# One cast of all positions, written-out gathers and stores issued by SyncE in the last stage of a state-space and expert layer

### Which function is being tuned?

```python
x = L0_attn_x                       # (8, 1024, 256)
xn = _layernorm(x, axis=-1)
x = x + _L0_attn_ref(xn, ...) + _L0_ffn_ref(xn, ...)

# _L0_attn_ref: rmsnorm, 256 -> 512 projection, causal 4-tap convolution, then for each of 512 channels
hc = jnp.einsum('bdr,drs->bds', hc, A) + u_t[:, :, None] * Bv[None]   # 16 states a channel
y = jnp.einsum('bds,ds->bd', hc, Cv)
return y @ Wout + b_out + res

# _L0_ffn_ref: 2 of 16 routed experts for each token, and 2 shared ones
topk_vals, topk_idx = jax.lax.top_k(s, TOP_K)
xe = jnp.einsum('bsd,eod->bseo', u, Wr) + br
routed = jnp.einsum('bse,bseo->bso', g_topk, xe)
return u + routed + shared
```

### What does the change do?

The positions of all tiles are cast by one GpSimd instruction before the first gather, into a buffer of 2 x 64 columns. GpSimd's gathers are written out for the 64 tiles instead of standing in a loop of four. VectorE's gate copy is dropped: the multiply-add takes the gate from PG at an address from a register. The stores of the output are issued by SyncE, ahead of the load of `partial` into the same buffer number, instead of by ScalarE.

```diff
@@ -1513,8 +1513,7 @@
             return ctx.enter_context(nc.semaphore(name))
 
         NBUF = 4
-        pos = sb("pos3", [P, NBUF, TOPK], U32)
-        gv = sb("gv", [P, 2, TOPK])
+        pos = sb("pos3", [P, TOPK, T], U32)
         G = sb("G3", [P, NBUF, TOPK, D])
         WO = sb("WO", [P, KI, D])
         ident = sb("ident3", [P, P])
@@ -1531,7 +1530,7 @@
         s_YTf = sem("p3_YT_of_first_steps")
         s_psO = sem("p3_projected")
         s_O = sem("p3_summed")
-        s_add = sem("p3_gates_staged_then_sums")
+        s_add = sem("p3_sums")
         s_pos = sem("p3_positions_staged")
         s_G = [sem(f"p3_results_gathered{n}") for n in range(NBUF)]
         s_R = [sem(f"p3_partial_loaded{n}") for n in range(NBUF)]
@@ -1563,29 +1562,42 @@
                         sp.dma_start(dst, src).then_inc(s_R[q], 16)
                 else:
                     sp.dma_start(R[:, q, :], steps(partial, q)).then_inc(s_R[q], 16)
-            with sp.Fori(1, NT // NBUF) as p:
+            def store(i, q):
+                wait_apart(sp, s_O, i + 1, s_passed)
+                if isinstance(i, int) and i < 2:
+                    for dst, src in first_steps(out.tensor, i, O[:, q, :]):
+                        sp.dma_start(dst, src).then_inc(s_out[q], 16)
+                else:
+                    sp.dma_start(steps(out.tensor, i), O[:, q, :]).then_inc(s_out[q], 16)
+
+            def turn(p):
                 for q in range(NBUF):
                     i = NBUF * p + q
-                    wait_apart(sp, s_O, i - NBUF + 1, s_passed)
+                    store(i - NBUF, q)
                     sp.dma_start(R[:, q, :], steps(partial, i)).then_inc(s_R[q], 16)
+
+            turn(1)
+            with sp.Fori(2, NT // NBUF) as p:
+                turn(p)
+            for q in range(NBUF):
+                store(NT - NBUF + q, q)
+            for q in range(NBUF):
+                sp.wait_ge(s_out[q], 16 * (NT // NBUF) + extra(q))
 
         @block.gpsimd
         def _(pool):
             def gather(i, r):
                 if not isinstance(i, int) or i >= NBUF:
                     pool.wait_ge(s_O, i - NBUF + 1)
-                nc.gpsimd.tensor_copy(pos[:, r, :], PG[:, 0, :, at(i)].rearrange("p k a -> p (k a)")).then_inc(s_pos, 1)
-                wait_apart(pool, s_pos, i + 1, s_passed)
                 for k in range(TOPK):
                     nc.gpsimd.indirect_dma_start(
                         out=G[:, r, k, :], out_offset=None, in_=results[:, :],
-                        in_offset=bass.IndirectOffsetOnAxis(ap=pos[:, r, k:k + 1], axis=0)).then_inc(s_G[r], 16)
-
-            for r in range(NBUF):
-                gather(r, r)
-            with pool.Fori(1, NT // NBUF) as p:
-                for r in range(NBUF):
-                    gather(NBUF * p + r, r)
+                        in_offset=bass.IndirectOffsetOnAxis(ap=pos[:, k, i:i + 1], axis=0)).then_inc(s_G[r], 16)
+
+            nc.gpsimd.tensor_copy(pos[:], PG[:, 0, :, :]).then_inc(s_pos, 1)
+            wait_apart(pool, s_pos, 1, s_passed)
+            for i in range(NT):
+                gather(i, i % NBUF)
 
         @block.tensor
         def _(pe):
@@ -1645,15 +1657,6 @@
                 nc.scalar.activation(Y[:, q, :].rearrange("p (e d) -> p e d", e=2), row.rearrange("p e a d -> p (e a) d"),
                                      ACT.Copy).then_inc(s_Y, 1)
 
-            def store(i, q):
-                act.wait_ge(s_O, i + 1)
-                if isinstance(i, int) and i < 2:
-                    for dst, src in first_steps(out_of, i, O[:, q, :]):
-                        act.dma_start(dst, src).then_inc(s_out[q], 16)
-                else:
-                    act.dma_start(steps(out_of, i), O[:, q, :]).then_inc(s_out[q], 16)
-
-            out_of = out.tensor
             stage(0, 0)
             stage(1, 1)
             def step(p):
@@ -1661,22 +1664,14 @@
                     if not isinstance(p, int) or p > 0 or q >= 2:
                         copy(NBUF * p + q, q % 2)
                     stage(NBUF * p + q + 2, q % 2)
-                    if not isinstance(p, int) or p > 0:
-                        store(NBUF * p + q - NBUF, q)
 
             step(0)
-            step(1)
-            with act.Fori(2, NT // NBUF - 1) as p:
+            with act.Fori(1, NT // NBUF - 1) as p:
                 step(p)
             for q in range(NBUF):
                 copy(NT - NBUF + q, q % 2)
                 if q < 2:
                     stage(NT - NBUF + q + 2, q)
-                store(NT - 2 * NBUF + q, q)
-            for q in range(NBUF):
-                store(NT - NBUF + q, q)
-            for q in range(NBUF):
-                act.wait_ge(s_out[q], 16 * (NT // NBUF) + extra(q))
 
         @block.vector
         def _(dve):
@@ -1685,12 +1680,11 @@
                 dve.wait_ge(s_R[q], 16 * n + 16 + extra(q))
                 if not isinstance(n, int):
                     dve.wait_ge(s_out[q], 16 * n + extra(q))
-                nc.vector.tensor_copy(gv[:, q % 2, :], PG[:, 1, :, at(i)].rearrange("p k a -> p (k a)")).then_inc(s_add, 1)
                 nc.vector.tensor_tensor(O[:, q, :], psO[q % 2][:, 0:D], R[:, q, :], ALU.add).then_inc(s_add, 1)
                 dve.wait_ge(s_G[q], 32 * n + 32)
                 for k in range(TOPK):
-                    dve.wait_ge(s_add, 3 * i + k + 2)
-                    nc.vector.scalar_tensor_tensor(O[:, q, :], G[:, q, k, :], gv[:, q % 2, k:k + 1], O[:, q, :],
+                    dve.wait_ge(s_add, 2 * i + k + 1)
+                    nc.vector.scalar_tensor_tensor(O[:, q, :], G[:, q, k, :], PG[:, 1, k, at(i)], O[:, q, :],
                                                    ALU.mult, ALU.add).then_inc(s_add if k == 0 else s_O, 1)
             def first(i):
```

### What does the profiler show before the change?

How to read it: one execution, slowest core, us unless ns; L and a number is a source line. 1 busy time by engine, 2 the same in 40 slices (tenths; PEclk the granted TensorE clock), 3 DMA queues, 4 the chain that set the end, 5 groups by cost and what they waited for, 6 DMA issues and landing times. The chain is left out here.

```text
span 1421.4 us, 32393 instructions
## 1 busy us (share of the span) xinstructions
PE 1099.7 (77%) x7724; PEld 781.5 (55%) x7725; DVE 732.8 (52%) x2797; ACT 471.0 (33%) x1569; POOL 595.7 (42%) x925
## 2 busy tenths in 40 slices
PE   5788878788870599899899997367777777877775
PEld 2444444444430477777677676356666665755554
DVE  4666666666652675665666575022333334444443
ACT  2443444444430123223222222222222221555552
POOL 4656666666555222312311322342222220666665
PEclk9988998988875799999999999688888888999998
DMA  4222222222221554444444455434444442555554
GB/s 151 84 83 80 89 89 76 86 89 78 85 82 54 191 174 131 160 165 136 148 164 152 140 172 167 90 101 108 116 105 116 104 119 72 165 160 161 159 161 136
DMA packets 186391, 173.93 MB, mean 122 GB/s; under 512 B 81670, under 2 KB 156839, under 8 KB 186024
## 3 DMA queue, kind: packets, MB, share of 16 engines
q1 hardware_dynamic: 163066, 125.11, 29.7%
q0 software_dynamic: 12288, 33.57, 7.4%
q10 hardware_dynamic: 10990, 14.69, 2.9%
HBM read 92.54 MB, written 80.74 MB: 122 GB/s over the span
## 5 line engine op out<-in xcount | busy, mean ns | idle before, releaser
L1058 PE MATMUL psYE<-W,XTE 128*128 x576 | 161.9, 404 | 9.4 <-issue 2.6
L1612 PE MATMUL psO<-WO,YT 128*128 128x256 f32 x512 | 127.9, 393 | 49.8 <-DVE O L1693 49.8
L456 PE MATMUL psU<-WIN,XT 128*128 128x512 f32 x256 | 164.7, 780 | 0.0
L1580 POOL DMA_INDIRECT G<-results,pos x128 | 124.8, 975 | 73.6 <-POOL pos L1577 51.1
L1441 PE MATMUL psM<-TM,US 128*128 128x160 f32 x512 | 96.7, 341 | 72.2 <-ACT YL L1360 57.5
L1296 POOL COPY US<-U 128x512 f32 (+1 forms) x64 | 68.0, 1067 | 192.5 <-PE psM L1441 192.3
L291 POOL DMA_INDIRECT rows<-XN,posu x128 | 128.0, 1000 | 46.8 <-issue 36.0
L888 POOL TENSOR_TENSOR DT<-XR,own 128x512 f32<-128x512 f32 x80 | 84.5, 1056 | 138.5 <-ACT XR L924 138.5
L1612 PEld LDWEIGHTS psO<-WO,YT 128*128 128x128 f32 x512 | 93.6, 193 | 73.1 <-issue 60.3
L1441 PEld LDWEIGHTS psM<-TM,US 128*128 128x128 f32 x512 | 84.5, 219 | 74.4 <-issue 74.4
L1416 DVE TENSOR_TENSOR U<-psC,YL 128x512 f32 (+1 forms) x64 | 63.8, 1039 | 119.4 <-PE psC L1474 119.3
(11 more groups left out here) (197 smaller groups left out, 2230.0 us busy)
## 6 DMA issues: line engine op xcount, KB each, us to landing
XE<-rows SPq DMA_DIRECT2D x144, 128.0 KB, 2.0
results<-YE SPq DMA_DIRECT2D x144, 128.0 KB, 1.9
DL<-stash_d SPq DMA_DIRECT2D x64, 256.0 KB, 2.8
stash_d<-Dsq SPq DMA_DIRECT2D x48, 256.0 KB, 2.1
X<-in_x SPq DMA_DIRECT2D x64, 128.0 KB, 2.1
partial<-acc SPq DMA_DIRECT2D x64, 128.0 KB, 2.2
TM<-responses SPq DMA_DIRECT2D x128, 64.0 KB, 2.8
R<-partial SPq DMA_DIRECT2D x62, 128.0 KB, 2.9
```

What stands on the lines that cost most here:

```text
L456: last = nc.tensor.matmul(psU[q][:], XT[:, q, k, :], WIN[:, k, :], start=(k == 0), stop=(k == KD - 1))
L1058: last = nc.tensor.matmul(psY[q][:], XTE[:, q, k, :], W[:, k, bass.ds(col, D)], start=(k == 0), stop=(k == KD - 1))
L1580: nc.gpsimd.indirect_dma_start(out=G[:, r, k, :], out_offset=None, in_=results[:, :], in_offset=bass.IndirectOffsetOnAxis(ap=pos[:, r, k:k ...
L1612: last = nc.tensor.matmul(psO[q][:, 0:D], YT[:, q, j, :], WO[:, j, :], start=(j == 0), stop=(j == KI - 1))
```

### How long did it take before?

| | us |
|---|---|
| median of 3 runs | 1419.94 (1418.76 to 1420.49) |
| the profiled execution | 1423.25 |
| its span in the profile | 1421.4 |
| busy in the span: PE, DVE, POOL, ACT | 1099.7, 732.8, 595.7, 471.0 |
| `phase3`'s gathers (POOL, L1580), 128 of them | 124.8, 975 ns each |
| `phase3`'s additions of gathered rows (DVE, L1693), 128 of them | 62.1, 485 ns each |

### What did the forecast say?

The prediction took the GpSimd gather queue to bound the last stage, with the other engines waiting for it. From 1420 us it took 42 us for cast and wait and added 2 us for stutters: 1380 us, between 1372 and 1397.

### Did it help?

Run time went down by 3.1%.

The kernel with the change takes 1376.39 us (median of 4 runs, 1369.47 to 1382.89); the kernel before takes 1420.22 us (4 runs, 1418.76 to 1423.09). The ratio is 0.969, 95% interval [0.965, 0.9729]: about 44 us faster. Every ratio here is of runs in the chip's faster state; one of 13 later runs of the kernel before, at 1438.58 us, was in the slower one.

A forecast was written before the change was run, and what follows sets the result against it.

The forecast's parts named there:

- A tile is the cast, 0.81 us, 0.97, 0.30 and 0.96 us, and will be two gathers with 0.30 us before each, 2.54 us: GpSimd's turn in the last stage: 3.25 us a tile falls to 2.54 us, taking 0.71 us from each tile.
- The fifth gather pair waits for the first sum, so only 59 of 64 tiles gain, 42 us: Start of the last stage: that wait leaves about 59 tiles gaining 0.71 us each, 42 us.
- TensorE needs 2.17 us a tile, so it doesn't become the bound: Last stage: TensorE's transposes follow each other at 2.17 us a tile, leaving 0.37 us to spare below 2.54 us.
- 2 us for stutters: Last stage: 2 us added, since TensorE and GpSimd are then near each other and more traffic is squeezed in.
- SyncE's two transfers a tile are covered by the four buffers: Last stage: SyncE issues two transfers a tile instead of one; four buffers, over 10 us, cover that.
- Nothing counted for the gate copy and the stores: Gate copy leaves VectorE, which was waiting anyway; stores leave ScalarE, which isn't the bound; nothing counted for both.
- The other side: gathers written out 64 times stall while their instructions are fetched, 1425 us: GpSimd fetching straight code: 0.8 us stall a tile, more than the 0.71 us saved, 1425 us; chance of slower 0.04.

### Why was the prediction right, and which step of it missed?

The main cause. The last stage was, and is, bound by GpSimd's issuing of the gathers, and the change took out of each tile a small cast of positions (0.20 us) and the wait for its result. First to last gather took 209.3 us before and 164.1 us after; those 45.2 us are the kernel's 44 us. It was shown from both sides. With only GpSimd's part of the change the kernel ran at 0.9694 of the time before, [0.9659, 0.9729], as with the whole of it (0.969). With that part undone and the rest kept, the stage took 223.3 us where it had been 217.1 us, nothing gained.

The prediction was 1380 us, between 1372 and 1397 us; measured were 1376.39 us. Net of stutters it took 40 us off the last stage, and 44.8 us went. Step by step:

- *A tile is the cast, 0.81 us, 0.97, 0.30 and 0.96 us, and will be two gathers with 0.30 us before each, 2.54 us.* Right: 2.53 us. That the 0.81 us were a wait for the result was then only read from the row; with the cast made one tile ahead the gap behind it was 0.16 us, and with the loop written out but the cast kept in each tile it stayed 0.81 us. So it was the wait, and not the loop's registers and branch.
- *The fifth gather pair waits for the first sum, so only 59 of 64 tiles gain, 42 us.* This step missed, and no row that it names shows such a wait. In the kernel after, the fifth pair's first gather starts at 1205.62 us, 0.30 us behind the one before it:

```profile
1203.32 1.00 DVE L1687 SCALAR_TENSOR_TENSOR O<-G,PG,O 128x256 f32<-128x256 f32 x2
1204.36 0.96 POOL L1593 DMA_INDIRECT G<-results,pos  x1 [0.30 <-issue]
...
1205.62 1.18 POOL L1593 DMA_INDIRECT G<-results,pos  x1 [0.30 <-issue]
```

  The first sum is ready at 1204.3 us, 1.3 us ahead of it. There is no such wait before the change either: the fifth tile's cast, at 1217.91 us, starts as the gather ahead of it ends, at 1216.95 + 0.96 us:

```profile
1216.95 0.96 POOL L1580 DMA_INDIRECT G<-results,pos  x1 [0.30 <-issue]
1217.91 0.20 POOL L1577 CAST pos<-PG 128x2 uint32 x1
```

  All the turns gained. From the first to the last pair there are 63: 63 x 0.71 = 44.7 us, where the term had 42 us. It was 3 us too small.
- *TensorE needs 2.17 us a tile, so it doesn't become the bound.* Right that it doesn't: GpSimd never waits for it, every gather starts 0.30 or 0.31 us after the last. The margin was smaller than the 0.37 us reckoned, by its busy time at least. That rose from 88.8 to 108.7 us in 120 us in the middle of the stage, 2.31 us for each of 47 tiles, with the ends of matmuls modelled by the profile. The granted clock there stayed at 1.00, the level of 2.4 GHz.
- *2 us for stutters.* They came: 21 gathers took over 1.01 us instead of 7, and the mean rose from 975 to 987 ns, 128 x 0.012 = 1.5 us. Two longer gaps that the stage had before were gone and made up for it: the gathers at 1212.34 and 1391.78 us had come after 1.15 and 2.13 us, 0.34 and 1.83 us more than usual in their places. So the balance is 44.7 + 0.3 + 1.8 - 1.5 = 45.3 us, against 45.2 us measured. The same two gaps stand in all three kernels in which GpSimd waits for a cast in each tile and VectorE reads its gates by register address; what makes them wasn't tried.
- *SyncE's two transfers a tile are covered by the four buffers.* Right: no wait for a load of `partial` or for a store stands among the waits of the changed stage.
- *Nothing counted for the gate copy and the stores.* Right for the changed kernel: from the first to the last gather it is 163.2 us without them and 164.1 us with them, by one trace each. They aren't neutral everywhere, though. With VectorE's part alone put into the kernel before, the stage took 222.1 us instead of 217.1 us; the kernel's time doesn't separate the two.
- *The other side: gathers written out 64 times stall while their instructions are fetched, 1425 us.* It didn't happen: from the first to the last gather no gap is over 0.31 us.

The bound is the issue and not the transfer. With rows of half the bytes the DMA traffic fell from 205 to 157 GB/s and the kernel took 1374.01 us, ratio 0.9659 [0.9578, 0.974], which can't be told from the 0.969 of the whole change. The gathers' median moved only from 960 to 955 ns.

### What carries over to other kernels?

Where an engine's queue is the bound, look at the idle time between its instructions before their durations: a 0.2 us cast of two columns cost 0.71 us a tile, since the next instruction had to wait for its result. Either make it once for all tiles, or, if that can't be, one turn ahead: that alone gave 32 of the 45 us in the stage (and 24 us in the kernel's time). And compare the changed stage from barrier to barrier: the same earlier stages began the last one anywhere from 1194 to 1214 us, enough to hide or to double an effect of 10 us.

### What did the runs show of the hardware?

A GpSimd instruction that starts while VectorE runs a multiply-add with two operands in SBUF can be held. With the cast one tile ahead, the row of VectorE beside the cast that took 0.40 us instead of 0.20 us is:

```profile
1297.37 1.01 DVE L1701 SCALAR_TENSOR_TENSOR O<-G,gv,O 128x256 f32<-128x256 f32 x2 [0.79 <-DMA G<-results,pos]
```

The row holds two multiply-adds of about 0.48 us, so the first ends at about 1297.86 us. The cast began inside it, at 1297.49 us, and ended at 1297.89 us. The next cast, at 1300.49 us, came just as the first multiply-add of its pair ended (1300.02 + 0.48 us) and took 0.20 us. Gathers show it too. In the kernel after the change:

```profile
1205.48 0.48 DVE L1687 SCALAR_TENSOR_TENSOR O<-G,PG,O 128x256 f32<-128x256 f32 x1
1205.62 1.18 POOL L1593 DMA_INDIRECT G<-results,pos  x1 [0.30 <-issue]
```

This gather began with 0.34 us of the multiply-add left and took 0.22 us more than 0.96 us. The one at 1332.33 us, in the kernel with VectorE's part alone, had 0.20 us left and took 1.03 us, 0.07 us more. In both, what is lost is what was left of the multiply-add, less 0.12 or 0.13 us. In the kernel before, the gather at 1334.67 us began as the first multiply-add of this row ended, at about 1334.70 us, took 0.96 us and lost nothing:

```profile
1334.22 1.01 DVE L1693 SCALAR_TENSOR_TENSOR O<-G,gv,O 128x256 f32<-128x256 f32 x2 [1.78 <-DMA G<-results,pos]
```

All gathers of the eight traces bear this out (a row of two multiply-adds split in half). Of 224 that began with 0.2 to 0.4 us of a multiply-add left, 214 took over 1.01 us; of 587 that began with none under way, 8 did, and none took over 1.05 us. Of 90 that began with 0.4 us or more left, so at a multiply-add's very start, only 24 were slow. In 46 of the 224 the multiply-add has a row of its own, and in every one of these the loss is what was left, less 0.11 to 0.14 us. The Trainium skill, "SBUF — State Buffer", section "SBUF: two separate sides", says that VectorE with two SBUF inputs and a GpSimd instruction that reads SBUF take turns on one shared port pair, "an **exclusive lock**, not a bandwidth split". These rows agree with it in that a GpSimd instruction is held until the multiply-add ends. They don't show the reverse: in the kernel with VectorE's part alone, a multiply-add ran from 1332.68 to 1333.21 us, wholly inside a gather of 1332.33 to 1333.36 us, so a gather doesn't keep VectorE out for its whole length. That the lock is the cause wasn't isolated.

Such meetings can lock into step. When GpSimd waits for its cast in each tile and VectorE reads the gates by register address, most tiles' second gather starts 0.1 to 0.3 us after a multiply-add began and is slow. In three kernels of this kind 47 to 53 of the 64 second gathers start so, 47 to 52 gathers take over 1.01 us, and the stages take 222.1 to 223.5 us, against 6 such starts, 7 slow gathers and 217.1 us with the gate copy. That the copy's removal brings the two engines into this step is what the comparison shows, from one trace for each kernel. Why they settle there wasn't tried.
